# The mixing stage of an attention and feed-forward layer in another order, with one set of its statistics made in the scan

### What does this kernel compute?

```python
delta_out, S = delta_rule_chunkwise(q, k, v_direct, beta)      # the scan, 4 heads of 64
local_long = causal_dwconv(v_in, fir_long)                     # 64 taps
local_short = causal_dwconv(v_in, fir_short)                   # 5 taps
head_stats(t)  # per token: mean, var, mean |x|, l2 norm of each head, averaged over the heads
stats = concatenate([head_stats(t) for t in (local_short, local_long, delta_out, v_direct)])
logits = (gelu(concatenate([hidden_states, stats]) @ Wg1 + bg1) @ Wg2 + bg2) / softplus(logit_temp)
p = clip(softmax(logits), 0.02); p = p / p.sum(-1)
o = p[0] * local_short + p[1] * local_long + p[2] * delta_out + p[3] * v_direct
o = o + sigmoid(conv_res_logit) * sigmoid(hidden_states @ Wres + bres) * local_short
og_in = concatenate([hidden_states, head_stats(o), head_stats(v_direct)])
og = sigmoid(gelu(og_in @ Wog1 + bog1) @ Wog2 + bog2)
out = rmsnorm(o * og, norm_w) @ Wo
```

### What does the change do?

The scan makes the statistics of its own output: DVE runs bn_stats for each head right after a tile is scaled, ACT sums the absolute values, and SyncE stores 25 numbers a token, which the mixing stage loads in place of computing them. In the mixing stage the lists of all five engines have another order and larger lags: a sequence is spread over steps 0 to 5 (its store is in step 6), buffers that live longer have four copies in place of two, the load of the transposed input is apart from the others, and SyncE's list is unrolled. The paths are numbered in another order, and rows of the weights of the statistics with them.

```diff
-            delta=dram("delta_d", [NT, P, D]),
+            delta=dram("delta_d", [NT, P, D]), moments=dram("moments_d", [NT, P, 1, 6 * H + 1]),
...
+        junk = spare[:, 2 * CH * CH:2 * CH * CH + 2 * D].rearrange("p (g n) -> p g n", g=2)
+        ds = sb("ds", [P, TPS, 2, NQ, 1, 6 * H + 1])
+        ds_out = [sem(f"s_ds_out{j}") for j in range(TPS)]
+        o_summed, o_abs = sem("s_o_summed"), sem("s_o_abs")
...
+            def store_moments(n, j):
+                first = (n - j) * (ST // TPS)
+                sp.wait_ge(o_abs, 2 * NQ * (n + 1))
+                sp.wait_ge(o_summed, 2 * NQ * (n + 1))
+                hold(sp, fence_sp)
+                for g in range(2):
+                    for s in range(4):
+                        sp.dma_start(moments_d[j][:, first + 4 * g + s], ds[CH * s:CH * s + CH, j, g, :, :, :]).then_inc(ds_out[j], 16)
+
+            unrolled(N, [(0, load_gram), (2, store_inverse), (0, load), (2, store), (3, store_moments)], ways=4)
...
+            def moments(g, q):
+                def f(n, j):
+                    if g == 0 and q == 0 and n >= TPS:
+                        dve.wait_ge(ds_out[j], (n - j) * 32)
+                    dve.wait_ge(o_taken[g], NQ * n + q + 1)
+                    for h in range(H):
+                        ins = v.bn_stats(ds[:, j, g, q, 0, 6 * h:6 * h + 6], o[:, j % 2, g, q, DV * h:DV * h + DV])
+                    ins.then_inc(o_summed, 1)
+                return f
...
-                           (0, invert(2 * q)), (0, mask(1, q)), (0, rest(1, q)), (0, state(0, q)), (0, outputs(0, q)),
-                           (0, invert(2 * q + 1))]
+                           (0, invert(2 * q)), (late, moments(0, (q - 1) % NQ)), (0, mask(1, q)), (0, rest(1, q)), (0, state(0, q)),
+                           (0, outputs(0, q)), (0, invert(2 * q + 1)), (late, moments(1, (q - 1) % NQ))]
...
+            def absolute(g, q):
+                def f(n, j):
+                    if g == 0 and q == 0 and (not isinstance(n, int) or n >= TPS):
+                        act.wait_ge(ds_out[j], (n - j) * 32)
+                    act.wait_ge(o_taken[g], NQ * n + q + 1)
+                    ready(act, o_abs, 2 * NQ * n + 2 * q + g - 1 if not isinstance(n, int) else max(0, 2 * NQ * n + 2 * q + g - 1))
+                    s_.activation(junk[:, g, :], o[:, j % 2, g, q, :], ACT.Abs,
+                                  accum_out=ds[:, j, g, q, 0, 6 * H:6 * H + 1]).then_inc(o_abs, 1)
+                return f
...
-                stages += [(late, state(1, (q - 1) % NQ)), (0, values(0, q)), (0, state(0, q)), (0, values(1, q))]
+                stages += [(late, state(1, (q - 1) % NQ)), (late, absolute(0, (q - 1) % NQ)), (0, values(0, q)),
+                           (0, state(0, q)), (late, absolute(1, (q - 1) % NQ)), (0, values(1, q))]
...
-    SHORT, LONG, DELTA, VAL = range(4)
+    SHORT, LONG, VAL, DELTA = range(4)
+    WEIGHT = (0, 1, 3, 2)
+    BNS, ABS = (SHORT, VAL, LONG), (VAL, LONG, SHORT)
...
+        st = sb("st", [P, 4, TPS, 1, 6 * H + 1])
+        bn, bo = sb("bn", [P, 3 * TPS * H, 6]), sb("bo", [P, TPS * H, 6])
...
-                past(sp, Z["abs_ready"], n, 4, 16)
+                past(sp, Z["abs_ready"], n, 4, 12)
+                past(sp, Z["ss_ready"], n, 4)
                 past(sp, Z["mixed"], n, 4)
+                hold(sp, Z["fence_sp"])
+                sp.dma_start(st[:, b, :, :, :], moments_d[n]).then_inc(X_in[b], 16)
...
+            def load_x(n, b):
                 past(sp, Z["hid2_ready"], n, 4)
                 hold(sp, Z["fence_sp"])
-                for k in (VAL, DELTA, LONG, SHORT):
-                    src = {VAL: tok["v"][n], DELTA: tok["delta"][n], LONG: loc_d[n, 0], SHORT: loc_d[n, 1]}[k]
-                    sp.dma_start(X[:, b, k, :, :], src).then_inc(X_in[b], 16)
                 sp.dma_start(xT[:, b, :, :], xnT_d[n]).then_inc(xT_in[b], 16)
...
-            pipeline(sp, B, [(0, load), (4, load_acc), (5, store)], 4)
+            unrolled(B, [(0, load), (1, load_x), (4, load_acc), (6, store)], 4)
...
+                g.tensor_copy(fe[:, b % 2, 3, 3:4, :], st[:, b, :, :, 6 * H].rearrange("p j t -> p t j")).then_inc(Z["sa_ready"], 1)
+                pool.wait_ge(Z["sa_ready"], n + 1)
+                moments(chains["a"], (
+                    (lambda row: w1[:, row, 0:3 * TPS * H], lambda i: bn[:, :, i]),
+                    (lambda row: w1[:, row, 3 * TPS * H:].rearrange("p (t j h) -> p t j h", t=1, j=TPS),
+                     lambda i: st[:, b, :, :, i:6 * H:6].rearrange("p j t h -> p t j h"))), w1, w1[:, 3, :], n, Z["ss_ready"])
...
-            pipeline(pool, B, [(1, value_features), (0, static_gate), (0, moments_in), (2, scale_heads), (1, moments_out)], 4)
+                moments(chains["h"], ((lambda row: w2[:, row, :], lambda i: bo[:, :, i]),), w2, ss[:, b, :], n, Z["oss_ready"])
+
+            pipeline(pool, B, [(2, value_features), (0, static_gate), (4, scale_heads), (2, moments_out), (0, moments_in)], 4)
...
+                for k in (LONG, DELTA):
+                    add_path(n, b, k, ch.link)
+                add_path(n, b, VAL, lambda ins: ins.then_inc(Z["mixed"], 1))
                 ch.end()
+
+            def stats_out(n, b):
...
-            pipeline(dve, B, [(0, stats(0)), (2, features2), (0, stats(1)), (1, logits), (0, stats(2)), (0, stats(3)),
-                              (1, weights), (2, gate), (1, combine), (0, features), (1, combine_rest), (3, finish)], 4)
+            pipeline(dve, B, [(2, logits), (4, gate), (2, weights), (2, combine), (3, features2), (1, features),
+                              (0, stats(SHORT)), (5, finish), (2, stats_out), (0, stats(VAL)), (0, stats(LONG))], 4)
...
-            pipeline(act, B, [(3, take_of), (2, take_fo), (0, absolute(0)), (2, gelu2), (1, exp_logits), (2, exp_gate),
-                              (0, absolute(1)), (0, norms), (0, take_fe), (0, gelu), (1, absolute2), (1, norms2)], 4)
+            pipeline(act, B, [(1, absolute(VAL)), (4, take_fo), (2, take_fe), (4, gelu2), (2, gelu), (1, absolute(LONG)),
+                              (4, exp_gate), (2, exp_logits), (5, take_of), (3, absolute2), (1, absolute(SHORT)), (1, norms),
+                              (3, norms2)], 4)
...
-            pipeline(pe, B, [(2, hidden2), (2, gate), (3, output), (0, hidden), (0, hidden_stats), (0, logit), (2, turn_of)], 4)
+            pipeline(pe, B, [(1, turn_fe), (3, hidden2_stats), (1, hidden_stats), (4, turn_of), (3, gate), (1, logit),
+                             (0, hidden), (2, hidden2), (4, output), (2, turn_fo)], 4)
```

More of the change, by code:

```diff
@@ L257, in constants @@
         for i, k in enumerate(STATS):
-            loads.append((wg1s[4 * i:4 * i + 4, :], a["Wg1"][D:D + 16, :].rearrange("(t k) n -> k t n", k=4)[k]))
+            of_k = a["Wg1"][D:D + 16, :].rearrange("(t k) n -> k t n", k=4)[k]
+            loads += [(wg1s[4 * i:4 * i + 2, :], of_k[0:2]), (wg1s[4 * i + 2:4 * i + 3, :], of_k[3:4]), (wg1s[4 * i + 3:4 * i + 4, :], of_k[2:3])]
             for t in range(2):
@@ L1271, in store @@
                         sp.dma_start(tokens["delta"][j][:, first + 4 * g + s], o[CH * s:CH * s + CH, b, g, :, :]).then_inc(o_out[b], 16)
-            unrolled(N, [(0, load_gram), (2, store_inverse), (0, load), (2, store)], ways=4)
+            def store_moments(n, j):
[7 more added lines that the diff above has]
+            unrolled(N, [(0, load_gram), (2, store_inverse), (0, load), (2, store), (3, store_moments)], ways=4)
+            for j in range(TPS):
+                sp.wait_ge(ds_out[j], 128 * (N // TPS))
             for b in range(2):
@@ L1394, in f @@
                             dve.wait_ge(o_out[j % 2], (n - j % 2) * 64)
+                            dve.wait_ge(o_abs, 2 * NQ * (n - 1))
                         dve.wait_ge(inv_in[j % 2], (n - j % 2) * 128 + 256)
@@ L1596, in load @@
             def load(n, b):
-                past(sp, Z["abs_ready"], n, 4, 16)
+                past(sp, Z["abs_ready"], n, 4, 12)
+                past(sp, Z["ss_ready"], n, 4)
                 past(sp, Z["mixed"], n, 4)
+                hold(sp, Z["fence_sp"])
+                sp.dma_start(st[:, b, :, :, :], moments_d[n]).then_inc(X_in[b], 16)
+                for k in (SHORT, LONG, VAL, DELTA):
+                    src = {VAL: tok["v"][n], DELTA: tok["delta"][n], LONG: loc_d[n, 0], SHORT: loc_d[n, 1]}[k]
+                    sp.dma_start(X[:, b, k, :, :], src).then_inc(X_in[b], 16)
+                sp.dma_start(br[:, b, :, :], tok["br"][n]).then_inc(br_in[b], 16)
+            def load_x(n, b):
                 past(sp, Z["hid2_ready"], n, 4)
                 hold(sp, Z["fence_sp"])
-                for k in (VAL, DELTA, LONG, SHORT):
-                    src = {VAL: tok["v"][n], DELTA: tok["delta"][n], LONG: loc_d[n, 0], SHORT: loc_d[n, 1]}[k]
-                    sp.dma_start(X[:, b, k, :, :], src).then_inc(X_in[b], 16)
                 sp.dma_start(xT[:, b, :, :], xnT_d[n]).then_inc(xT_in[b], 16)
```

(75 more changed lines are left out.)

46 lines of the change are left out of this document (21 added, 25 removed).

### What did one profiled run look like?

The page is one execution under the profiler, slowest core; times in us unless marked ns, Lnnn a source line. Parts: engine busy times, 40 slices in busy tenths (PEclk is TensorE's granted clock), DMA queues, the critical chain, the costliest instruction groups (busy, mean ns, idle before and its releaser), DMA issues. The chain is left out here.

```text
span 3956.8 us, 78473 instructions
## 1 busy us (share of the span) xinstructions
PE 3373.0 (85%) x23650; PEld 2375.8 (60%) x23650; DVE 2915.4 (74%) x7965; ACT 1948.1 (49%) x4364; POOL 1603.0 (41%) x2142
## 2 busy tenths in 40 slices
PE   1799999999999788888875987899999688888886
PEld 0566666666666344444445986788888355555554
DVE  3788888888888566667656992778544688888885
ACT  1444544444454466666642433121222577777774
POOL 0345445444544555555530001323332245545443
PEclk9999999999999999999987998899999688777777
DMA  9211111111111255555558996766765534444431
GB/s 217 60 56 56 58 57 56 57 58 56 56 58 56 66 148 152 153 148 153 151 147 226 293 304 204 161 162 165 177 154 132 173 127 149 150 145 150 148 125 43
DMA packets 743680, 514.96 MB, mean 130 GB/s; under 512 B 364168, under 2 KB 695072, under 8 KB 740384
## 3 DMA queue, kind: packets, MB, share of 16 engines
q1 hardware_dynamic: 729104, 481.19, 44.7%
q0 software_dynamic: 9600, 29.37, 2.2%
q10 hardware_dynamic: 4752, 1.50, 0.2%
HBM read 307.29 MB, written 221.38 MB: 134 GB/s over the span
## 5 line engine op out<-in xcount | busy, mean ns | idle before, releaser
L634 PE MATMUL banks<-wgu,f_xT 128*128 128x352 f32 x2048 | 643.3, 467 | 27.3 <-ACT f_xT L578 23.6
L634 PEld LDWEIGHTS banks<-wgu,f_xT 128*128 128x128 f32 x2048 | 380.6, 191 | 252.3 <-issue 60.3
L938 PE MATMUL banks<-p_xT,wqkv 128*128 128x512 f32 x768 | 386.3, 633 | 40.5 <-DVE p_y L795 27.4
L652 PE MATMUL banks<-wd,f_hT 128*128 128x256 f32 (+1 forms) x1536 | 377.5, 387 | 2.6 <-ACT f_hT L602 2.6
L1161 PE MATMUL banks<-l_win,l_band 128*64 128x64 f32 x4096 | 301.4, 335 | 74.2 <-DMA l_band<-bands_d 53.8
L1161 PEld LDWEIGHTS banks<-l_win,l_band 128*64 128x64 f32 x4096 | 299.3, 169 | 76.2 <-issue 74.1
L652 PEld LDWEIGHTS banks<-wd,f_hT 128*128 128x128 f32 (+1 forms) x1536 | 280.7, 189 | 98.7 <-issue 42.4
L793 DVE SCALAR_TENSOR_TENSOR p_y<-banks,taps,p_y 128x511 f32<-128x511 f32 x320 | 237.0, 741 | 133.0 <-ACT p_y L862 127.4
L607 ACT COPY f_dn<-banks 128x256 f32<-128x256 f32 x128 | 47.9, 374 | 516.9 <-PE banks L652 516.9
L1696 DVE BATCH_NORM_STATS2 m_bn<-m_X 128x6 f32<-128x64 f32 x2048 | 268.2, 210 | 22.3 <-DMA m_X<-loc_d 16.6
L938 PEld LDWEIGHTS banks<-p_xT,wqkv 128*128 128x128 f32 x768 | 138.8, 199 | 203.3 <-issue 139.7
(11 more groups left out here) (234 smaller groups left out, 7827.5 us busy)
## 6 DMA issues: line engine op xcount, KB each, us to landing
loc_d<-l_loc SPq DMA_DIRECT2D x16, 2048.0 KB, 12.8
s_qk<-qkT_d SPq DMA_DIRECT2D x64, 512.0 KB, 6.4
m_X<-loc_d SPq DMA_DIRECT2D x64, 512.0 KB, 6.7
bands_d<-taps_d SPq DMA_DIRECT2D x4, 4096.0 KB, 37.6
f_x<-in_hidden_states SPq DMA_DIRECT2D x128, 128.0 KB, 2.1
xnT_d<-f_xT SPq DMA_DIRECT2D x128, 128.0 KB, 1.8
f_keep<-in_hidden_states SPq DMA_DIRECT2D x128, 128.0 KB, 2.0
acc_d<-f_dn POOLq DMA_DIRECT2D x128, 128.0 KB, 2.1
```

Of the source, the lines that this page charges most:

```text
L634: ins = t.matmul(psum[2 + 2 * m + half][:, 0:GH], xT[:, b, 2 + k, :], c["wgu"][:, k, at:at + GH], start=k == 0, stop=k == 1)
L652: ins = t.matmul(psum[1][:, 0:D], hT[0:w, b, k, :], c["wd"][0:w, k, :], start=k == 0, stop=k == 5)
L938: ins = t.matmul(banks[:, p % 2, :], c["wqkv"][:, k, i // 2, (i % 2) * P:(i % 2 + 1) * P], xT[:, b, k, :], start=k == 0, stop=k == 1)
```

### How long did it take before?

| | |
|---|---|
| median time | 3969.05 us |
| profiled execution: its own time, its span | 3958.33 us, 3956.8 us |
| busy over the span: PE, DVE, ACT, POOL | 85%, 74%, 49%, 41% |
| first tile of the mixing stage is loaded from | 3075.77 us on |
| mixing stage, 3100 us on: table loads of ACT | 5 lines, 29 to 31 times each, mean 1283 ns |
| scan: one stage of 8 tiles, from the distance of equal instructions | 8.48 us for 2 tiles |
| granted clock in the scan (3000 to 3050 us), in the mixing stage (3400 to 3600 us) | 1.00, 0.79 |

### What was predicted before the run?

The prediction took the mixing stage to be bound by a ring of waits between DVE, ACT and PE, no engine full. Gain 122 - 17 (fill and drain) - 12 (scan) - 5 (stores) = 88 us: 3880 us, between 3835 and 3925.

### What happened to the run time?

Change in run time: -1.4%.

The changed kernel took 3911.93 us (median of 4 runs, 3910.03 to 3914.02), the kernel before 3970.91 us on the same chips. The ratio is 0.9864, 95% interval 0.9839 to 0.9889: 1.4% faster, some 54 us. The profiled execution took 45 us less than that of before. In the profile DVE is VectorE, ACT is ScalarE, PE is TensorE, PEld its weight loads, and POOL is GpSimd.

A forecast was written before the change was run, and what follows sets the result against it.

The forecast's parts named there:

- a ring of waits with no full engine: Mixing stage before: no engine is full; the missing 3.8 us of DVE a sequence are waits in a ring.
- 25.0 us a sequence: Mixing stage before: time per sequence, from 256 first-pass bn_stats in 100 us, 64 to a sequence.
- VectorE's wait for the exponential: Mixing stage before: DVE waits for the exponential on ACT, 2.3 us a time, part of its missing 3.8 us.
- PE's waits for the Gelus: Mixing stage before: PE waits for the Gelus while DVE waits for the exponential; no separate size given.
- The saved work: Mixing stage: sixteen bn_stats a sequence (2.1 us of DVE) and four Abs (1.6 us of ACT) go to the scan.
- 21.2 us a sequence: Mixing stage after: time per sequence, 3.8 us less than before, 122 us over 32 sequences.
- PE's own work: Mixing stage after: PE needs 21.1 us a sequence at clock 0.79, less if the clock rises.
- a ring estimated at 20: Mixing stage after: logits, exponential, weights, mix and features, then statistics' transposes, Gelu and logits; 20 us from the durations.
- TensorE's clock rises as its idle time closes: Mixing stage after: PE would need less than 21.1 us if its idle time closes and the clock rises from 0.79.
- For the scan 12 us: First 280 us of the scan: added bn_stats bring DVE near full, 12 us lost; nothing in the later part.
- for the hand-over 5: Between scan and mixing stage: the extra small stores cost 5 us.
- for fill and drain 17: Ends of the mixing stage: two more steps of fill and drain give back some 17 us.

### Why the prediction came out right in direction and too large in size

**What made the kernel faster is the order, not the work that was moved.** The forecast was 3880 us (3835 to 3925), 88 us less; measured were 3911.9, some 54 to 59 less. With the new order and lags alone, and all statistics still in the mixing stage, the kernel took 3885.8 us (ratio 0.9817). With the statistics moved alone, in the old order, it took 3978.4 us (1.0052). So the order gave the whole gain, and the moved statistics cost time.

**The old step.** The prediction took the mixing stage as a ring of waits with no full engine; that was right. It read 25.0 us a sequence off a window of 100 us; the starts of the mix are 25.8 us apart. It put the gap down to VectorE's wait for the exponential (40.1 us in 19 waits, 2.1 us each) and PE's waits for the Gelus. The first was not what held the step: with that wait removed in the old kernel the time rose to 4033.2 us. ScalarE's table load and exponential then stood in a ring of PE and ScalarE that was longer: second Gelu, gate, output projection, hidden layer, first Gelu, logits, copies and eight absolute values, 25.0 us in the chain of waits. With the absolute values taken out of it the kernel took 3976.2 us, and part of the chain went another way round, through the square roots and VectorE, in 24.8 us. That several rings of nearly one length held the old step fits all of this, but rests on reading the chains. No single link that was tried shortened the step; the new lists, which spread a sequence over six steps, did. Which of their moves were needed was not taken apart, nor was the share of the two table loads that they save.

**The saved work.** The prediction took 2.1 us of bn_stats off VectorE's step and 1.6 us of absolute values off ScalarE's. In the old order that work only became waiting: VectorE's wait for the exponential went from 40.1 to 82.2 us in 500 us, and the step stayed at 25.9. In the new order the mixing stage took 806.0 us with this work in it and 803.7 us without, so as measured it was worth some 2 us. Part of its worth may be hidden: only the kernel without this work has VectorE's second stall, 18.0 us in five rounds. The new order with all statistics and without a jump was not run.

**The step that was mis-sized: 21.2 us a sequence.** The mean was 23.2, so a step got 2.5 us shorter and not 3.8. In each round of four steps two took mostly 21.7 to 22.0 us and the one after the long one some 24, but the long one took 28.3 to 29.0. The main cause is the jump of VectorE's loop: behind it VectorE stood idle 4.5 to 4.9 us ahead of the logits and 3.4 to 4.1 us between two small instructions of the weights, both on the path that PE and ScalarE then wait for. With VectorE's list written out, so that it never jumps, and nothing else changed the kernel took 3854.5 us and a step 21.3; with the jump merely turned to ahead of the statistics, 3864.5 us. So the jump took 47 to 57 us of the gain. In the old order the same jump was free: written out, the kernel before took 3966.6 us, ratio 0.9994. There the jump took 2.7 to 2.9 us with idle DMA engines, of which 2.3 us were covered by work that VectorE still had; in the new order it fell on the loads of the next sequence, took 5.7 to 6.0 us, and only 1.4 us were covered. The prediction looked for waits between engines only, and did not ask what the new list puts behind the jump, or what runs beside it. The Trainium skill, page "Runtime: NRT & Kernel Launch", section "Instruction fetch mechanics", states that a taken branch to a place that is no longer held makes the engine wait for a fetch by DMA. The traces agree: an 8 KB packet of the kind "instruction" lies between each of these jumps and the next instruction, and it starts 0.9 us after the branch with idle DMA engines, 3.7 to 4.0 us after it with full ones. Why there is a second stall, with a packet of its own, stays open.

**What set the step then.** The forecast step was about PE's own work, 21.1 us, with VectorE at 19.1 and a ring estimated at 20. Without the jump PE was busy 197.7 us of 200, and a step took 21.3: PE does set it. That the two figures lie so close is partly luck: with 25.8 us a step PE's work before was 21.7 us and not 21.1.

**The clock.** The prediction held open that TensorE's clock rises as its idle time closes. It went the other way: PE was busy 184.3 us of 200 for 168.5, and the granted clock fell from 0.79 to 0.72. Without the jump it was 0.76.

**The scan and the ends.** For the scan 12 us and for the hand-over 5 were allowed, for fill and drain 17. Measured in the profiled executions: 22.9, 7.6 and 1.5. So 15.5 us too much here made up for 13.5 us too little there, and that is luck. With the statistics left in the mixing stage the scan took 577.5 us and the hand-over 8.2, against 596.5 and 15.4 in the changed kernel: 26 us. The extra stores explain the hand-over: 16 of them stand at its end. The scan's term is not settled: the same scan code took 596.5 us here and 574.0 us in the run with the statistics moved alone, against 573.6 before. PE waited for VectorE's part of it 14.9 and 7.6 us in them, and 6.0 us before.

### What carries over to other kernels?

A loop of many instructions can stall its engine at the jump, 2.7 to 6.1 us here. Turn the list so that the jump falls where no loads run and where nobody waits soon for the work behind it; long work just ahead of it hides part of the stall. Turning the list changes no order and brought about 1%. When an engine's list holds many links of one item, look for the rings in the chain of waits and expect a second behind the first. In the old order here, work taken off an engine that waits bought nothing, and neither of the two single moves that were tried shortened the step. Price each half of a combined change by itself: here one half hid a loss.

### What did the runs show of the hardware that was not expected?

The same jump took 2.7 to 2.9 us with idle DMA engines and 5.7 to 6.1 us with full ones, and engine work already handed over hid 2.3 us of it. In the changed kernel a second stall came some instructions later (4.08 us, inside a run of instructions of 0.17 us); with the list turned round, or with all statistics in it, it did not. Both are "issue" in the waits.

TensorE worked with hardly a gap (0.23 us at 3495.8) and still had its clock halved. Timeline of PE in the changed kernel, in a step without a jump:

```profile
3500.96 1.71 PE L1994 MATMUL banks<-wog,m_g 128*128 128x1 f32 x8
3502.53 3.55 PE L1988 MATMUL banks<-wg,m_g 128*128 128x4 f32 x16
3505.94 6.43 PE L1951 MATMUL banks<-m_xT,wg 128*128 128x512 f32 x8
```

and the windows over it:

```profile
3500.96:3505.90 4.94, 4.94 (x25) 4.94 (x25) 3.02 (x24) 2.17 (x6) 2.67 (x11) 0.50 1.10 351
3505.90:3510.00 4.10, 4.10 (x6) 1.86 (x7) 3.45 (x15) 3.26 (x14) 2.82 (x10) 0.50 1.10 339
```

In and right after 24 matmuls of one and four columns the granted clock was 0.50, that is 1.2 GHz. It had fallen before them: it was 1.00 from 3494 to 3497.8 us and 0.50 from 3498 us on, while PE did matmuls with 16 rows of weights and transposes. So these runs do not show which of these matmuls it fell for. The eight wide ones behind them took 6.43 us; in the kernel before they took 3.60 us, at 2.4 GHz, as they stood behind the output projection. The new order puts the gate and the logits side by side, ahead of the widest matmuls: their mean went from 592 to 889 ns, with 8 in a step (4.7 us of summed durations for 7.1). The output projection, which now stands behind the wide ones, gained as much. Before and after, 3200 to 3850 us:

```profile
L1883 PE MATMUL banks<-wo,m_ofT 128*128 128x256 f32 x400 | 145.3, 542 | 0.0
```

```profile
L1941 PE MATMUL banks<-wo,m_ofT 128*128 128x256 f32 x448 | 101.3, 379 | 0.0
```

With 16 of these in a step that is 8.7 us of summed durations before and 6.1 after. So the slow clock fell on other matmuls, and these two groups about even out.
